# Scan layer: other places for the eight steps whose product GpSimd makes

## The edit

One table is changed. Eight steps are pooled as before, and every step computes what it did; steps 6, 8, 10, 15 and 17 become steps of VectorE's own, and 7, 9, 12, 16 and 22 are pooled instead. By the same table the loads of B, TensorE's spreads and ScalarE's decays follow.

```diff
     CRING, BRING = 4, 2
-    POOLED = (2, 4, 6, 8, 10, 15, 17, 19)
+    POOLED = (2, 4, 7, 9, 12, 16, 19, 22)
     OWNED = STEPS - len(POOLED)
     BU_AHEAD = 3
```

## The program it belongs to

```python
dt = jax.nn.softplus(dt_r @ W_dt.T + b_dt)
A = -jnp.exp(A_log)

def step(state, inp):
    dt_t, B_t, C_t, u_t = inp
    dA = jnp.exp(dt_t[:, :, None] * A)
    state = dA * state + dt_t[:, :, None] * B_t[:, None, :] * u_t[:, :, None]
    y = jnp.einsum('bin,bn->bi', state, C_t)
    return (state, y)
```

## Baseline

| what | us |
|---|---|
| median of 3 runs | 9736.31 (9732.23 to 9750.95) |
| profiled execution, its time | 9726.04 |
| profiled execution, its span | 9724.2 |
| VectorE busy in the whole span | 7673.2 (79%) |
| GpSimd busy | 6769.1 (70%) |
| TensorE matmuls busy | 8604.1 (88%) |
| ScalarE busy | 5636.7 (58%) |
| VectorE, step with its own product, start to start (scans at 5068.88 and at 5072.42) | 3.54 |
| VectorE, pooled step, start to start (scans at 5016.15, next product at 5018.53) | 2.38 |
| GpSimd, product with C (L1351), mean of 2048 | 2.361 |
| GpSimd, product du*B (L1342), mean of 512 | 2.360 |

### One profiled run, no edit

One profiled execution on the slowest core, in us unless ns is written; L12 is line 12 of the kernel. 1 busy time (PEld: TensorE's weight loads), 2 busy tenths in 40 slices (PEclk: granted clock), 3 DMA queues, 4 the chain that ended last, 5 costly groups with the idle time before them and its releaser, 6 DMA issues. The chain is left out here.

```text
span 9724.2 us, 147314 instructions
## 1 busy us (share of the span) xinstructions
PE 8604.1 (88%) x39146; PEld 5441.9 (56%) x39250; DVE 7673.2 (79%) x9029; ACT 5636.7 (58%) x10400; POOL 6769.1 (70%) x3316
## 2 busy tenths in 40 slices
PE   8999998978898898888988888888899888888778
PEld 2774676645555555555555555555555555555557
DVE  7005201249999999999999999999999999999976
ACT  1222122346667776667776677766677766777542
POOL 0000000139999999999899999999998999999820
PEclk9999999989989988999899889889888989998899
DMA  0000001433333333333333333333333333333342
GB/s 25 13 13 26 9 13 45 139 98 104 107 104 107 105 104 103 108 105 105 105 104 107 106 106 105 104 104 108 106 103 105 103 108 105 106 103 106 94 146 69
DMA packets 582826, 884.28 MB, mean 91 GB/s; under 512 B 57203, under 2 KB 242519, under 8 KB 580967
## 3 DMA queue, kind: packets, MB, share of 16 engines
q1 hardware_dynamic: 582039, 874.93, 29.4%
HBM read 778.24 MB, written 96.47 MB: 90 GB/s over the span
## 5 line engine op out<-in xcount | busy, mean ns | idle before, releaser
L1351 POOL TENSOR_TENSOR mm_hc<-mm_h,mm_c 128x1024 f32<-128x1024 f32 x2048 | 4804.6, 2361 | 539.0 <-DVE mm_h L1301 503.7
L1301 DVE TENSOR_TENSOR_SCAN mm_h<-mm_da,mm_carry,mm_p_x 128x512 f32<-128x512 f32 x3072 | 3758.3, 1266 | 0.0
L1052 PE MATMUL mm_p_y<-mm_ident,mm_hc 128*128 128x128 f32 x16384 | 2505.8, 303 | 115.3 <-POOL mm_hc L1351 62.3
L1052 PEld LDWEIGHTS mm_p_y<-mm_ident,mm_hc 128*128 128x128 f32 x16384 | 2057.0, 155 | 695.0 <-issue 559.5
L1283 DVE TENSOR_TENSOR mm_p_x<-mm_du,mm_p_b 128x512 f32<-128x512 f32 x3072 | 1950.3, 681 | 134.0 <-issue 69.9
L1185 ACT ACTIVATE mm_da<-mm_dt,mm_a 128x512 f32<-128x512 f32 x3072 | 2044.1, 715 | 12.6 <-POOL mm_dt L1332 2.6
L1294 DVE TENSOR_TENSOR_SCAN mm_h<-mm_p_x,mm_carry,mm_bu 128x512 f32<-128x512 f32 x1024 | 1253.6, 1266 | 248.7 <-POOL mm_bu L1342 145.1
L1342 POOL TENSOR_TENSOR mm_bu<-mm_du,mm_b 128x1024 f32<-128x1024 f32 x512 | 1208.5, 2360 | 1.9 <-DMA mm_b<-bc 1.7
L1173 ACT ACTIVATE mm_p_x<-mm_dt,mm_a 128x512 f32<-128x512 f32 x1024 | 703.3, 691 | 810.9 <-DVE mm_h L1301 810.8
L1033 PE MATMUL mm_p_b<-mm_parts,mm_pick 48*128 48x512 bf16 x1536 | 656.5, 427 | 526.1 <-DVE mm_p_x L1283 524.8
L1191 ACT ACTIVATE mm_carry<-mm_h,mm_keep_now 128x2 f32<-128x2 f32 x2047 | 591.0, 289 | 777.2 <-DVE mm_h L1301 626.5
(11 more groups left out here) (232 smaller groups left out, 9534.3 us busy)
## 6 DMA issues: line engine op xcount, KB each, us to landing
mm_c<-bc SPq DMA_DIRECT2D x2048, 256.0 KB, 3.2
mm_b<-bc SPq DMA_DIRECT2D x512, 256.0 KB, 3.6
xn<-fc_xn SPq DMA_DIRECT2D x256, 128.0 KB, 2.1
mm_xn<-xn SPq DMA_DIRECT2D x64, 512.0 KB, 4.5
mix<-mm_out SPq DMA_DIRECT2D x128, 256.0 KB, 3.4
co_xo<-mix SPq DMA_DIRECT2D x128, 256.0 KB, 2.8
at_xT<-in_xT SPq DMA_DIRECT2D x4, 2048.0 KB, 10.8
at_xnow<-in_x SPq DMA_DIRECT2D x16, 512.0 KB, 4.4
```

The costliest lines, as they stand in the source:

```text
L1052: mm = nc.tensor.matmul(y_block(tb, j), hc[:, k % HB, j, tb * P:(tb + 1) * P], ident_sb[:, :], is_transpose=True, start=False, stop=(k % N ...
L1301: nc.vector.tensor_tensor_scan(h[:, k % 4, j, :], da[:, k % 4, j, :], p_x[:, j, :], carry[:, p, k, j:j + 1], ALU.mult, ALU.add).then_inc(s ...
L1351: nc.gpsimd.tensor_tensor(hc[:, k % HB, :, :], h[:, k % 4, :, :], c_sb[:, k % CRING:k % CRING + 1, :].broadcast_to([P, 2, T]), ALU.mult).t ...
```

## Forecast, written ahead of the run

VectorE was taken as the bound in the scan layer, with its work unchanged. Its waits summed to -107 - 19 + 94 = -32 us, so 9704 us, range 9640 to 9780 us.

## Measured

The kernel now needs 0.52% more time.

| | before | after |
|---|---|---|
| median, us | 9740.85 (5 runs, 9732.23 to 9750.95) | 9793.91 (5 runs, 9778.60 to 9800.11) |
| ratio, 95% interval | | 1.0052 (1.0041 to 1.0063) |
| span of the profiled execution, us | 9724.2 | 9792.1 |
| VectorE busy, us | 7673.2 | 7667.0 |

A forecast was written before the change was run, and what follows sets the result against it.

The forecast's parts named there:

- VectorE as the bound, and a sum of waits: Scan layer: VectorE almost never idle, its work unchanged, so the change is a sum of its waits, -32 us.
- GpSimd's wait while every second step is pooled: Early pooled scans: with gaps of three GpSimd falls behind no more; about 38 us of 145.1 stay, 107 us less.
- The decay after SiLU: Pooled step moved from 15 to 16: ScalarE's decay waits 1.2 us per chunk instead of 1.5, 19 us less.
- The wait at step 22: Newly pooled step 22: ScalarE's decay comes late behind two dt blocks, 1.5 us in each chunk, 94 us more.
- The slower case of the prediction: ScalarE late every chunk, 2.1 us at step 16, 2.2 at step 22: +72 us, 9808 us; chance of slower 0.28.

## Afterwards

### Why the prediction was wrong

The prediction was a sum of waits of VectorE, -107 us for GpSimd's product, -19 for the decay after SiLU, +94 for a new wait at step 22, together 32 us faster, 9704 us. The kernel took 9793.91 us, 53 slower than before.

**The main cause.** The table pools step 22, that is, GpSimd makes its du*B, and the decay of a pooled step is made late: ScalarE writes it into a bank of PSUM that VectorE's scan of the step before must have read, and makes it behind everything that stands ahead of it in its program. At step 22 two dt blocks stand there, products of TensorE for the next chunk that ScalarE copies out, and TensorE delivers them late. VectorE waits there 3.6 us in each chunk on average, 225 us in all. Against that GpSimd's waits fell by about 100 us, and those for the decay that ScalarE makes after its SiLU for the next chunk, at step 15 and now at 16, by 49 us.

With the dt blocks, and the y and gate blocks behind them, one step later in the tables and nothing else altered, the wait at step 22 fell to 8 us and the kernel took 9583.8 us, 210 us less; with the same edit on the old table, where step 22 is not pooled, it took 9773.8 us against 9746.6 for the kernel before, so the edit is no gain by itself. That ScalarE holds the decay back comes from the order of its program: in the chunk looked at VectorE's first scan of step 21 had read the bank at about 5100.8, and ScalarE began the decay of step 22 at 5104.95. The Trainium skill, page "PSUM — Partial Sum Buffer", section "Engine vs sequencer instructions", says that ScalarE's queue is "strict FIFO". The trace agrees: ScalarE sat idle for 3.40 us ahead of the dt block, though the decay of step 23 behind it needed only the scans up to step 19, which had ended at 5094.89.

**VectorE as the bound, and a sum of waits: right.** The three terms came to -100, -49 and +225 us; with 6 us less for waits on the carry (the state that ScalarE passes on to the next chunk), the idle time before pooled scans grew by 70 us, and the span of the profiled execution by 68.

**GpSimd's wait while every second step is pooled: right.** The step said that GpSimd falls behind only while the pooled steps stand two apart. 38 us were forecast to stay; 17.8 did by name, about 45 with the 27.1 at step 9 that the profile puts down to ScalarE where GpSimd ended last (in one chunk its product ended at 5058.46 and the scan began at 5058.58). So about 100 us went, where 107 were forecast. With the first five places alone spread and the last three left as they were, the kernel took 9625.1 us, 115 us less than before: the gain was there.

**The decay after SiLU: right in sign, too small.** The pooled step was moved from 15 to 16, which gives ScalarE a step more to catch up. 77 us were forecast to stay at step 16, 46 did.

**The wait at step 22: the step that failed.** The prediction had the place and the reason right, ScalarE late behind two dt blocks, but the size wrong: +94 us were forecast and 225 measured. It priced the wait at 2.2 us for one chunk of the old trace, and then scaled it down to 1.5 us because the wait at step 15 of that chunk lay above its mean by as much. The two have nothing to do with each other: in the trace before, VectorE waited between nothing and 3.3 us at step 15, and the dt block came 6.2 to 6.3 us after the read of y at step 19 in 62 of 63 chunks. The wait at step 22 is the time from that read to the dt block, and what ScalarE needs from the block to the first half of the decay, less what VectorE needs from the read to the end of step 21. VectorE needs 10.6 us; ScalarE needs 6.6 us where the second dt block comes in time. With the 6.2 us of the trace before, about 2.3 us were due in each chunk, not 1.5. That mean was to be had from the old trace.

The rest, from 2.3 to 3.6 us, came from what the table changed ahead of step 22. From SiLU to the dt block it took 26.3 us on average before and after, but VectorE reached the read at step 19 in 19.1 us instead of 20.1, mostly because it no longer waited as long after SiLU; so the block came 7.16 us after the read, 0.9 more. About a microsecond for each chunk that was gained ahead of step 19 was waited for again at step 22. The other 0.4 us are ScalarE's: in half of the chunks it waited 0.3 to 0.8 us for the second dt block as well, and needed 7.0 us on average, not 6.6.

**The slower case of the prediction: near by luck.** It gave 9808 us, 14 from the measured time, but by other terms: 141 us at step 22, where 225 came, and 38 us more at step 16, where 49 less came.

**The clock.** TensorE's mean granted clock in the scan layer was 0.88 after the change and 0.89 to 0.90 before. It was not the main cause, but it added to the wait at step 22. In 28 of 62 chunks after the change the first half of the projection to B and C, which lies between SiLU and the dt block, took 3.5 us instead of 2.0; the dt block came 1.0 us later in them and VectorE waited 4.3 us, against 3.0 in the other 34. By this difference the slow chunks account for about 36 of the 225 us, an estimate. With the dt, y and gate blocks one step later the wait was 1.2 us in the slow chunks and 0.1 in the others, so what was gained by the order is about 3 us in both. With 18 and 20 pooled in place of 19 and 22 the mean clock was 0.88 to 0.89 as well, and the kernel took 9664.8 us, 129 us less than the changed one.

**What stays open.** The chain from SiLU to the dt block is not a constant: with only step 17 moved to 22 it took 30.4 us and the kernel 10000.9 us, though the read came later. By the timelines the first output product of TensorE started 2.9 us later there and took 1.1 us longer, at a lower clock in the chunk looked at. A spread of B (TensorE's copy of B over the partitions) that waits for VectorE stood ahead of the output products in TensorE's program; moving that one spread back took 1.5 of these 4 us away (28.8 us, 9917.0 us). What makes the other 2.5 us was not tried.

### What to carry to other kernels

When a table moves work between engines, look for each new place at what the in-order engine that now has to deliver late has ahead of it, and price that wait from the mean over all periods, not from one scaled by another wait. Spreading a cluster and moving a late item past a block of foreign work were two changes here: alone, the first took 115 us off and the second put 260 us on. Together they cost 53 us, not the sum of the two, so each is best timed alone and both once more together. Where an engine gains time ahead of a block that another chain delivers, it gets that gain only if the chain shortens too.

### What the runs showed of the hardware

TensorE's clock fell inside a chunk where it had stood idle. After the change TensorE waited 3.23 us for VectorE and then 1.14 us for ScalarE ahead of the first half of the projection to B and C; that half took 3.59 us and the second, of the same size, 1.88:

```profile
5071.71 0.39 PE L1033 MATMUL mm_p_b<-mm_parts,mm_pick 48*128 48x512 bf16 x1 [3.23 <-DVE mm_p_x L1283]
...
5076.66 3.59 PE L1021 MATMUL mm_p_w<-mm_u,mm_w_x 128*112 128x512 f32 x4 [1.14 <-ACT mm_yg L1127]
...
5081.44 1.88 PE L1021 MATMUL mm_p_w<-mm_u,mm_w_x 128*112 128x512 f32 x4
```

The windows view of the changed kernel over the two halves (granted clock third from the end of the row):

```profile
5076.60:5080.20 3.60, 3.54 (x5) 1.08 (x5) 3.60 (x5) 3.57 (x7) 3.60 (x3) 0.53 0.41 99
5080.20:5084.00 3.80, 3.80 (x19) 2.07 (x19) 3.01 (x3) 3.03 (x6) 3.72 (x2) 1.00 0.25 81
```

0.53 is close to the lower of the two levels, 1.2 GHz, and 1.00 is the upper, 2.4 GHz. So in this chunk TensorE's waits cost 1.7 us more behind them. This did not happen in every chunk: the half took 2.7 to 3.8 us in 28 of 62 chunks after the change and 3.0 to 3.7 us in 21 before it, and 2.0 to 2.4 us in the others.
